# Feature products and low halves of the second head chunk moved to GpSimd, two value blocks ahead of the first turn, weight splits in other steps

**Trace summary.** How to read it: one execution, slowest core, us unless ns; L and a number is a source line. 1 busy time by engine, 2 the same in 40 slices (tenths; PEclk the granted TensorE clock), 3 DMA queues, 4 the chain that set the end, 5 groups by cost and what they waited for, 6 DMA issues and landing times.

```text
span 407.5 us, 6706 instructions
## 1 busy us (share of the span) xinstructions
PE 382.9 (94%) x2234; PEld 254.4 (62%) x2234; DVE 313.9 (77%) x908; ACT 230.6 (57%) x451; POOL 112.2 (28%) x163
## 2 busy tenths in 40 slices
PE   7997886999999999999999999999879899999995
PEld 6666555765565565565565565564445388888884
DVE  2757899899889889889889889889113457999955
ACT  4964242476676676676676676676675836444100
POOL 8579200111321321321321321366475200000000
PEclk9998999799999999999999999999998999999999
DMA  6152656000360360351261257200000000000003
GB/s 206 32 101 42 102 97 98 3 2 0 55 99 10 50 98 17 48 93 20 45 98 22 44 97 237 99 2 1 5 0 2 0 2 0 0 2 0 2 0 103
DMA packets 12906, 19.69 MB, mean 48 GB/s; under 512 B 5492, under 2 KB 8564, under 8 KB 12872
## 3 DMA queue, kind: packets, MB, share of 16 engines
q1 hardware_dynamic: 10328, 18.18, 22.3%
q0 software_dynamic: 1536, 1.07, 1.6%
q10 hardware_dynamic: 1008, 0.02, 0.1%
HBM read 5.26 MB, written 1.05 MB: 15 GB/s over the span
## 4 chain that ended last, share of the span: by engine, by line
PE 79%; DVE 10%; ACT 6%; DMA 2%; issue 2%; SPq 1%; POOL 0%; DVEq 0%; ACTq 0%
PE ps L938 19%; PE ps L912 17%; PE ps L877 16%; PE ps L841 7%; PE ps L743 5%; PE ps L745 5%; PE ps L744 5%; DVE ps L1237 3%; PE ps L899 2%; ACT pr L691 2%; DVE mpart L1230 2%; DMA x_sb<-_attn_hidden_states_dram 2%; PE ps L825 1%; DVE gauss L1088 1%; PE ps L805 1%
## 5 line engine op out<-in xcount | busy, mean ns | idle before, releaser
L691 ACT ACTIVATE pr<-ps 128x512 f32<-128x512 f32 (+2 forms) x320 | 157.3, 561 | 81.4 <-PE ps L938 79.8
L1237 DVE CUSTOM_DVE_ANT_0 ps<-ps,causal 128x512 f32<-128x512 f32 (+3 forms) x256 | 145.7, 614 | 20.2 <-PE ps L877 18.4
L938 PE MATMUL ps<-q_st,k_st 67*128 67x512 f32 (+7 forms) x384 | 126.7, 373 | 0.4 <-DMA q_st<-m_t 0.4
L877 PE MATMUL ps<-k_st,q_st 65*128 65x512 f32 (+5 forms) x384 | 117.4, 363 | 3.6 <-DVE mpart L1237 2.1
L938 PEld LDWEIGHTS ps<-q_st,k_st 67*128 67x128 f32 (+1 forms) x384 | 68.0, 190 | 67.6 <-ACT pr L691 41.9
L912 PE MATMUL ps<-pr,vx 128*32 128x512 f32 (+3 forms) x768 | 82.5, 503 | 1.0 <-ACT o_sb L677 1.0
L877 PEld LDWEIGHTS ps<-k_st,q_st 65*128 65x128 f32 (+1 forms) x384 | 69.4, 195 | 16.1 <-DVE mpart L1237 6.1
L539 POOL TENSOR_SCALAR_AFFINE_SELECT pr<-pr 128x512 f32<-128x512 f32 x64 | 40.6, 635 | 115.8 <-ACT pr L691 115.8
L1230 DVE TENSOR_REDUCE mpart<-ps 128x2 f32<-128x256 f32 (+2 forms) x96 | 54.8, 596 | 8.3 <-PE ps L877 8.3
L1237 DVE DVE_READ_ACCUMULATOR2_ANT mpart<- 128x1 f32 x256 | 35.9, 140 | 0.0
L912 PEld LDWEIGHTS ps<-pr,vx 128*32 128x32 f32 x768 | 15.2, 108 | 23.7 <-ACT pr L691 14.8
(11 more groups left out here) (186 smaller groups left out, 494.2 us busy)
## 6 DMA issues: line engine op xcount, KB each, us to landing
q_st<-base_hiq SPq DMA_DIRECT2D x28, 64.0 KB
k_st<-base_hik SPq DMA_DIRECT2D x28, 64.0 KB
q_st<-feat_hiq SPq DMA_DIRECT2D x28, 64.0 KB
k_st<-feat_hik SPq DMA_DIRECT2D x28, 64.0 KB
x_sb<-_attn_hidden_states_dram SPq DMA_DIRECT2D x4, 256.0 KB, 5.3
raw<-in_L_ffn_w_gate_dram SPq DMA_DIRECT2D x1, 1024.0 KB, 4.9
raw<-in_L_ffn_w_up_dram SPq DMA_DIRECT2D x1, 1024.0 KB, 7.1
wd<-in_L_ffn_w_down_dram SPq DMA_DIRECT2D x1, 1024.0 KB, 9.1
```

The source lines that it names most:

```text
L691: act.activation(pr[:, s % NP, 2 * hh + vs[0]:2 * hh + vs[-1] + 1, d:BANK], src, ACT.Exp, scale=SCALE).then_inc(exp_done, 1)
L877: mm = pe.matmul(ps[:, slot, at:at + n], q_st[b][0:rows, hh, i * P:(i + 1) * P], k_st[b][0:rows, hh, first:first + n], start=(v == v0), st ...
L938: mm = pe.matmul(ps[:, bank, j * width:(j + 1) * width], k_st[b][0:rows, hh, kt * P:(kt + 1) * P], q_st[b][0:rows, hh, q:q + width], start ...
L1237: ins = dve.tensor_tensor_reduce(out=ps[:, slot, at:at + n], in0=ps[:, slot, at:at + n], in1=causal[:, BANK - n:BANK], scale=1.0, scalar=- ...
```

**Timings so far.**

- median of 3 runs: 409.96 us (409.67 to 410.95)
- the profiled execution, its own time: 409.22 us
- its span, with a mean granted PE clock of 0.983: 407.5 us
- PE busy: 382.9 us (94%)
- DVE busy: 313.9 us (77%)
- ACT busy: 230.6 us (57%)
- POOL busy: 112.2 us (28%)
- chain of waits that ended last, by engine: PE 79%, DVE 10%, ACT 6%, DMA 2%, issue 2%

**Computes.**

```python
q, k, v = heads(x @ Wq.T), heads(x @ Wk.T), heads(x @ Wv.T)
scores = q @ k.T / sqrt(hd)                                   # causal
gauss = exp(-0.5 * sum((x - pos)**2) / scales**2)             # for q and for k: x is q or k
dirp  = tanh((x - pos) . dirn)                                # 8 of each per head and token
splat = (amp * qg) @ kg.T + strength * (amp * qg * qd) @ (kg * kd).T
attn  = (1 - blend) * softmax(scores) @ v @ Wo.T + blend * softmax(scores + sensitivity * splat) @ v @ Wo.T
x = layernorm(x + attn)
h = silu(x @ w_gate) * (x @ w_up);  keep the 2 largest of each 4 in |h|
out = layernorm(x + h_sparse @ w_down)
```

**Patch.**

- `second_feature` is new on POOL: behind the memsets it makes the products and low halves of features 4 to 7. For q the amplitude's scale, which was in DVE's one instruction, is a tensor_scalar of its own, with a wait on the new semaphore `scaled`. The "mul" and "lo" items leave DVE's order.
- `use("v", 1)` leaves the maxima of pair 0 and stands beside `use("v", 2)`, ahead of `turn_max`.
- The splits stand in steps n = 3 to 5 of pair 6 and n = 3 to 7 of pair 7, where they were in n = 4 to 7 of each.

```diff
--- before.py
+++ after.py
@@ -131,15 +131,9 @@
         f = TPG + n // UNIT
         if n % UNIT == 0 and f < len(features):
             before += [use("gauss", *features[f]), use("dirp", *features[f])]
-        if n % UNIT == UNIT - 1 and f < len(features):
-            before.append(("mul", f))
-        if n % UNIT == 1 and TPG < f:
-            before.append(("lo", f - 1))
-        if n == len(late) - UNIT + 2:
-            before.append(use("v", 1))
         before.append(it)
     nexts = stream[per_pair:per_pair + LEAD]
-    before += ([("rows", 0), use("v", 2), ("turn_max", 0)] + nexts[:LEAD // 2] + [use("v", 3)] + nexts[LEAD // 2:])
+    before += ([("rows", 0), use("v", 1), use("v", 2), ("turn_max", 0)] + nexts[:LEAD // 2] + [use("v", 3)] + nexts[LEAD // 2:])
     at_step = [[] for _ in steps]
     sent = per_pair + LEAD
     total_t, total_m = float(sum(cost_t)), float(sum(cost_m))
@@ -174,7 +168,7 @@
     assert sent == len(stream) and turn_in <= 0
     after = [("turn_out", PAIRS - 1, 1)]
     vector_items = before + [it for here in at_step for it in here] + after
-    ring = [it for it in vector_items if it[0] not in ("rows", "a", "d", "mul", "lo")]
+    ring = [it for it in vector_items if it[0] not in ("rows", "a", "d")]
     ring_at = {it: r for r, it in enumerate(ring)}
 
 
@@ -310,7 +304,7 @@
         spread, by_row = sem("spread"), sem("by_row")
         a_pe, a_act, a_dve = sem("a_pe"), sem("a_act"), sem("a_dve")
         own_ready = sem("own_ready")
-        feat_f, feat_h, feat_l = sem("feat_f"), sem("feat_h"), sem("feat_l")
+        feat_f, feat_h, feat_l, scaled = sem("feat_f"), sem("feat_h"), sem("feat_l"), sem("scaled")
         attn_done = sem("attn_done")
         reused = [sem(f"reused{b}") for b in range(NB)]
         st_loaded = [[sem(f"st_loaded{b}{hh}") for hh in range(2)] for b in range(NB)]
@@ -514,6 +508,25 @@
             for b in range(1, NB):
                 constant_rows(b)
 
+            def second_feature(f):
+
+                c, w, hf = features[f]
+                cols = slice(hf * BANK, hf * BANK + BANK)
+                if w == 0:
+                    pool.wait_ge(a_act, A_ACT[a_index[("gauss", c, w, hf)] + 1])
+                    pool.tensor_scalar(gaussian(c, w, cols), gaussian(c, w, cols), spk[:, c, 12:13], None,
+                                       ALU.mult).then_inc(scaled, 1)
+                    pool.wait_ge(scaled, hf + 1)
+                pool.wait_ge(a_act, A_ACT[a_index[("dirp", c, w, hf)] + 1])
+                pool.tensor_tensor(gaussian(c, w, cols), gaussian(c, w, cols), directional(c, w, cols),
+                                   ALU.mult).then_inc(feat_f, 1)
+                pool.wait_ge(feat_h, f + 1)
+                pool.tensor_tensor(feat_lo[w][:, c, cols], gaussian(c, w, cols), feat_hi[w][:, c, cols].bitcast(F32),
+                                   ALU.subtract).then_inc(feat_l, 1)
+
+            for f in range(TPG, len(features)):
+                second_feature(f)
+
 
             def slices():
                 for n, (src, hi, lo) in enumerate(((raw[0], wg_hi, wg_lo), (raw[1], wu_hi, wu_lo))):
@@ -553,6 +566,8 @@
                 pool.tensor_tensor(dst, otmp[:, :, :, 0, :], otmp[:, :, :, 1, :], ALU.add).then_inc(attn_done, 1)
 
             work = list(enumerate(slices()))
+            SPLIT_STEPS = ([(PAIRS - 2, n) for n in range(TPG - 1, 2 * TPG - 2)]
+                           + [(PAIRS - 1, n) for n in range(TPG - 1, 2 * TPG)])
             maxima(0)
             for s in range(len(steps)):
                 mask(s)
@@ -561,7 +576,7 @@
                         maxima(it[1])
                     elif it[0] == "turn_out":
                         blend_sum(it[1], it[2])
-                if steps[s][0] >= PAIRS - 2 and TPG <= s % SPP < 2 * TPG and work:
+                if (steps[s][0], s % SPP) in SPLIT_STEPS:
                     m, (n, src, hi, lo) = work.pop(0)
                     split(m, n, src, hi, lo)
             assert not work
@@ -842,7 +857,7 @@
                 return mm
 
             def item(it):
-                if it[0] in ("rows", "d", "mul", "lo"):
+                if it[0] in ("rows", "d"):
                     return
                 if it[0] == "a":
                     opening_use(it[1])
@@ -1199,12 +1214,6 @@
                     continue
                 if it[0] == "d":
                     opening_read(it[1])
-                    continue
-                if it[0] == "mul":
-                    opening_read(a_index[("dirp", *features[it[1]])])
-                    continue
-                if it[0] == "lo":
-                    feature_low(it[1])
                     continue
                 slot = ring_bank[min(r, len(ring) - 1)]
                 if it[0] == "rows":
```

**Estimate beforehand.** PE bounds the steps, DVE the stretch from 47 to 69 us. The terms 3.9 + 1.6 + 1.5 - 0.2 = 6.8 us off 409.96 gave 403.2 us, range 401.0 to 406.6.

**Outcome.** Faster: a run takes 1.3% less time than it did.

The change took 405.1 us (median of 4, 404.2 to 406.15) where the kernel before took 409.9 (409.67 to 410.95): a ratio of 0.987 [0.985, 0.990], 4.8 us less. Repeated later with twelve executions beside twenty-three of the kernel before, it was 404.89 against 409.34, 0.989 [0.986, 0.992]. The forecast was 403.2, with 401.0 to 406.6 around it: the sign and the range held, and the gain came out at some 70% of the 6.8 us summed. The profiled execution took 404.20 us (span 402.4), against 409.22.

The account below looks back on a forecast made before the run.

Parts of the forecast that it names:

- What bounds the kernel: PE has no gap in the steps until pair 6, so its gain or loss ahead of them carries to the end.
- Eight instructions off DVE: Late maxima of pair 0: 5.0 us come off DVE, 1.1 lost running dry, 3.9 us kept (2.9 to 5.0).
- sign of being wrong: Pair 0: PE's gaps from 50 to 62 grow so that DVE runs dry by more than 2 us.
- POOL's prices: Features 4 to 7: tensor_scalar 1.12 us, tensor_tensor 1.55; the chain ends at 64.3, hidden ahead of DVE's last item.
- Value blocks and clock: Turn of pair 0: PE waits 0.7 us instead of 2.17, full clock stays; 1.6 us gained (1.4 to 2.4).
- Splits of pair 6: Change to pair 7: L1219 falls from 1.54 to 0.18 us, PE's wait goes; 1.5 us gained (0 to 2.0).
- Splits of pair 7: A third split ahead of the blend of step 6 makes PE wait 0.2 us (0 to 0.6).
- B: Around the first turn the clock falls all the same through PE's many short waits; 1.6 us lost, 404.8; chance 0.12.
- A: POOL's last low half meets and holds DVE's rows ahead of the first turn; 3.0 us lost, 406.2; chance 0.13.
- C: Pair 6 gains nothing, as ACT or the stored maxima hold the change of pairs; 404.7; chance 0.10.
- D: Slower: POOL's feature chain becomes the path and delays ACT's first exp of the steps; 413.7; chance 0.04.

Follow-up runs that it names:

- s6: The change with each feature's PE work halved, Gaussian matmuls ahead of a unit's first item, directional ones ahead of its fourth: 402.03 us, 0.982 of the kernel before.
- s5: The kernel before with only value block 1 moved ahead of the first turn: 409.77 us, 1.001 of the kernel before.
- s3: The change with value block 1 back among the maxima of pair 0: 404.41 us, 0.989 of the kernel before.
- s1: The kernel before with only the weight splits in the change's steps: 409.13 us, 0.998 of the kernel before.
- s9: The change with one more tensor_tensor on POOL ahead of each of the four low halves: 406.2 us, 0.993 of the kernel before.

**Why the prediction was right, and where it was off.**

- **What bounds the kernel:** right. PE's lead at the first scores of pair 0 (4.05 us) was there undiminished at the turn of pair 7 (5.51, less the wait of 1.55 that had gone: 3.96).
- **Eight instructions off DVE, 3.9:** right in mechanism, a microsecond too much. The rows came 3.10 us earlier, 2.9 less the lead at the start: the lower end. The term that failed is "it runs dry for 0.3 to 0.5 us in each of the three units, 1.1 in all": it was 0.51, 0.62 and 0.96, 2.1 in all, just over the 2 us that the prediction gave as a sign of being wrong. I counted nearly four items in hand behind each block; the ring had fewer. s6 shows the same by taking it away.
- **POOL's prices, 1.12 and 1.55:** off in both, in opposite directions: 2 x 1.57 + 8 x 1.28 = 13.4 us against 14.6 reckoned, and the end at 63.3 instead of 64.3. Hidden, as said, with more room. The one-input operation with its scalar from a tile was the slower here.
- **Value blocks and clock, 1.6:** 4.05 less 2.9 leaves 1.2 at the first scores, but not in the way said. "I expect the clock to stay" failed. It fell from 62.7, while PE still had the last items, and half of the value work ran at 1.2 GHz. The window from 54 to 58 that I took for proof, and that is fuller still in the change (3.72 of 4), had a feature's block in it; the last ten items had none once block 1 was gone. That this is why the clock fell fits the twelve traces, but is not shown. So PE and not DVE set the turn, 1.1 us after the rows. Behind the turn the full clock came as said, and the wait of 1.43 us went. The first scores stood 4.65 us behind the turn, not 4.4; the reason was in part another: DVE paces the ten items there. The stored maxima landed 2.9 us after issue (2.3 in the earlier trace rows), with the loads beside them to which I had given nothing, at about 72.0; no wait for them showed. s5 and s3 show what the moved block is worth, alone and in the change: nothing that can be told.
- **Splits of pair 6, 1.5:** right, 1.40 here; s1 has 1.3 at equal clock, the term of pair 7 included. L1219 stands at 0.18, as said.
- **Splits of pair 7, -0.2:** the net of the traces is -0.29, by luck. PE waited 1.63 us for the third split, not 0.2, since it got there at full clock, and what made up for it was that the low clock of the earlier trace rows's stretch (0.76 and 0.50 above) did not come in this execution. The step that failed was to take PE's arrival from a stretch that had run at half clock (before: 304 to 309).
- **The sum:** 2.9 + 1.2 + 1.4 - 0.3 = 5.2 against 6.8, and 5.0 measured between the profiled executions. **The rivals:** B (the clock falls all the same, 404.8) half happened, and its time is the nearest: the clock fell ahead of the turn and was whole behind it; A did not happen and is real, by s9, but costs 0.6 us and not 3.0; C and D did not happen.

What stays open is why the clock is lost in one execution and kept in the next at the same place of the same kernel. The runs only show where it happens and what it costs. Nor was it tried whether deeper rings would do what the halved units do, or whether the clock ahead of the turn hangs on the number of items behind the last feature's work.

**What to carry to other kernels.**

Work taken off the engine that bounds pays only until that engine runs dry, so compare the longest block of its feeder with what the buffers between them hold; here cutting that block in two gave 2.3 us on top of the 4 of the whole change. GpSimd can take elementwise work at twice VectorE's time for nothing while it would stand idle, if it ends ahead of VectorE instructions of the kind that s9 showed held. And where one step of the clock weighs 1.3 us, compare levels at equal clock before believing or dismissing a gain of one microsecond, and never take PE's arrival time from a stretch that ran at half clock.

**What the runs showed of the hardware.**

- The time of one kernel goes in steps with the mean granted clock: 0.979, 0.983, 0.987, 0.991, 1.28 us for each 0.004 over all kernels here. A stretch that runs at 1.2 GHz in one execution runs at 2.4 in another of the same kernel (the change from 34 to 38: 0.67 in the first profile, 1.00 in the second).
- In the change the clock fell at about 62.7, behind 4 us (58 to 62) of which PE was busy for 3.59, with no wait over 0.25 us; in the kernel before it stayed at 1.00 where PE was busy for 3.15 of 4 (54 to 58), and fell at about 69.5, 2 us into PE's wait of 2.17. A busy share by itself did not tell where it would fall.
- VectorE's tensor_scalar of 16 columns from SBUF is held by a running GpSimd tensor_tensor just as a tensor_tensor is: 1.23 us for 0.17 (s9).
- On GpSimd a 128x512 f32 tensor_scalar whose scalar comes from a tile (1.57 us) is slower than a contiguous tensor_tensor (1.28), and a rounding tensor_scalar with a constant on strided input is faster (1.12) than a tensor_tensor on it (1.55).
